# Decoder layer on eight cores: the linear weights' clamp remainder as a third TensorE product, and the weight tables scaled in mid-loop

**Trace summary.** The page is one execution under the profiler, slowest core; times in us unless marked ns, Lnnn a source line. Parts: engine busy times, 40 slices in busy tenths (PEclk is TensorE's granted clock), DMA queues, the critical chain, the costliest instruction groups (busy, mean ns, idle before and its releaser), DMA issues.

```text
span 240.8 us, 7767 instructions; the slowest of 8 cores (239.5 to 240.8 us)
## 1 busy us (share of the span) xinstructions
PE 225.2 (94%) x3358; PEld 186.5 (77%) x3358; DVE 153.4 (64%) x291; ACT 134.7 (56%) x261; POOL 94.7 (39%) x102
## 2 busy tenths in 40 slices
PE   7898989899799988899999999999999999999973
PEld 2686986677578767798899988998889888885461
DVE  2158766146554435848496598856865989655784
ACT  2265525643445504766685756666647665679171
POOL 1115564276553432942522687245543093000001
PEclk9999999999999999999999999999999999999998
DMA  5999495101302026621233040405000000000001
GB/s 118 272 234 219 127 264 193 67 9 41 85 4 64 21 85 203 192 86 39 72 106 89 3 171 4 166 12 175 3 3 3 3 3 0 7 5 4 0 0 38
DMA packets 12277, 19.19 MB, mean 80 GB/s; under 512 B 1239, under 2 KB 10068, under 8 KB 12244
## 3 DMA queue, kind: packets, MB, share of 16 engines
q1 hardware_dynamic: 12244, 18.71, 27.5%
HBM read 18.48 MB, written 0.23 MB: 78 GB/s over the span
## 4 chain that ended last, share of the span: by engine, by line
PE 48%; DVE 7%; ACT 5%; issue 2%; DVEq 0%; ACTq 0%
PE banks L1336 12%; PE banks L156 11%; PE banks L169 10%; PE banks L1358 8%; ACT xa_PB L1514 2%; DVE xa_X L1705 2%; PE banks L1386 2%; PE banks L1374 1%; DVE xa_PB L1640 1%; PE banks L1415 1%; PE banks L1315 1%; PE banks L1440 1%; DVE xa_V L191 1%; ACT L1592 1%; ACT xa_RAW L1546 0%
## 5 line engine op out<-in xcount | busy, mean ns | idle before, releaser
L1514 ACT ACTIVATE xa_PB<-banks,xa_BIA,xa_SCL 125x896 f32<-125x896 f32 x48 | 50.1, 1096 | 32.1 <-PE banks L1336 31.6
L134 POOL TENSOR_TENSOR all_CW<-all_CTX,all_CH 128x500 fp32r<-128x500 f32 x24 | 31.9, 1329 | 55.4 <-ACT all_CH L129 55.2
L1640 DVE TENSOR_SCALAR xa_PB<-xa_PB 125x1792 f32<-125x1792 f32 (+1 forms) x25 | 28.4, 1135 | 28.1 <-ACT xa_PB L1514 28.0
L169 PE MATMUL banks<-all_WVhigh,all_CH 128*125 128x256 f32 x96 | 28.1, 292 | 0.0
L169 PE MATMUL banks<-all_WVlow,all_CH 128*125 128x256 f32 x96 | 27.0, 281 | 0.0
L169 PE MATMUL banks<-all_WVhigh,all_CW 128*125 128x256 f32 x96 | 26.9, 280 | 0.0
L822 ACT ACTIVATE la_PE<-banks,la_NM 112x112 f32<-112x112 f32 x32 | 10.9, 352 | 19.8 <-DVE la_NM L933 19.8
L156 PE MATMUL banks<-all_CH,all_WKhigh 128*128 128x500 f32 x48 | 21.1, 440 | 0.5 <-PEq L466 0.5
L169 PEld LDWEIGHTS banks<-all_WVhigh,all_CH 128*125 128x125 f32 x96 | 17.8, 185 | 2.2 <-issue 1.3
L156 PE MATMUL banks<-all_CW,all_WKhigh 128*128 128x500 f32 x48 | 18.6, 388 | 0.0
L156 PE MATMUL banks<-all_CH,all_WKlow 128*128 128x500 f32 x48 | 18.6, 387 | 0.0
(11 more groups left out here) (240 smaller groups left out, 605.0 us busy)
## 6 DMA issues: line engine op xcount, KB each, us to landing
all_CTX<-in_ctxT SPq DMA_DIRECT2D x12, 500.0 KB, 4.1
xa_RAW<-in_w_gating SPq DMA_DIRECT2D x4, 512.0 KB, 5.5
la_QUT<-in_W_quT SPq DMA_DIRECT2D x4, 384.0 KB, 10.9
la_QUT<-in_W_o SPq DMA_DIRECT2D x3, 512.0 KB, 6.2
xa_RAW<-in_w_linear SPq DMA_DIRECT2D x2, 512.0 KB, 6.0
la_KUA<-in_ku SPq DMA_DIRECT2D x1, 520.0 KB, 7.3
la_WVO<-in_W_qr SPq DMA_DIRECT2D x2, 256.0 KB, 9.2
la_WVO<-in_W_qr SPq DMA_DIRECT2D x4, 128.0 KB, 10.8
```

The lines of the kernel that those rows point to most:

```text
L134: nc.gpsimd.tensor_tensor(self.CW[:, j % 2, kt, :], self.CTX[:, j % 2, kt, :], self.CH[:, j % 2, kt, :], ALU.subtract).then_inc(self.low, 1)
L169: mm = nc.tensor.matmul(v_bank[0:TK, i * H:(i + 1) * H], parts[a][:, j % 2, kt, tokens], self.WV[c][:, kt, :], start=(kt == 0 and a == c), ...
L1514: nc.scalar.activation(PB[:, n % PB_RING, i, :, :], banks[0:TK, 2 * i:2 * i + KT, 0:QW], ACT.Exp, scale=SCL[:, at:at + 1], bias=BIA[:, at: ...
L1640: nc.vector.tensor_scalar(e, e, E_HI, E_LO, ALU.min, ALU.max).then_inc(clipped, 1)
```

**Starting point.**

| what | value |
|---|---|
| runs | 245.87, 242.9, 272.09 us (median 245.87) |
| profiled execution | 242.66 us, span 240.8 us |
| TensorE busy | 225.2 us, 94% of the span |
| VectorE, ScalarE, GpSimd busy | 153.4 us, 134.7 us, 94.7 us |
| granted TensorE clock, mean of a core | 0.997 to 1.000 |
| TensorE's waits for other engines, 160 to 228 us | 1.5 us in four entries |
| output products of the tail (L1433) | 32, the first starts at 232.18 us, the last group of four at 236.94 us and takes 0.64 us |
| doubled table WL8x2 (GpSimd, L1295) | 6.20 us, from 194.47 us |
| VectorE, subtraction of the remainder (L1742) | 4, 0.62 us each, the last 1.04 us from 235.84 us |
| VectorE, start of the weight clamp at 187.02 us to the end of the low keys (L199) at 190.95 us | 3.9 us |
| VectorE, eight-bit rows of the second group (L1705) | 0.41 us, from 228.98 us |
| ScalarE table load (L1592) | 1.28 us, from 228.89 us |

**Reference program.**

```python
def _qdot(x, w, out_dtype=BF16):
    return jnp.dot(x.astype(E4M3), w.astype(E4M3), preferred_element_type=out_dtype)
ff_gate = _qdot(x, w_gating[0])            # 256 -> 1024
gate_value = jax.nn.gelu(ff_gate)
ff1 = _qdot(x, w_gating[1])
activations = gate_value * ff1
outputs = _qdot(activations, w_linear)     # 1024 -> 256
...
x = x + _L0_xattn_ref(_layernorm(x), ctx_2048, mask, ...)
x = x + _L0_ffn_ref(_layernorm(x), w_gating, w_linear)
```

**Patch.** Three things. The remainder is no longer formed by VectorE: the halved value H8 and its clamp C8, both in eight bits and kept for all four half-tiles, go to TensorE as they are, with the weights times 2 and times -2 (new table WL8n). The eight-bit rows X8 are turned by a product with the identity, straight from eight bits into float32, and their widened copy XQ goes. The doubled table is made by GpSimd in step 12 instead of step 19, the new one in step 15. Three filler products (stay_busy) of the second group go too.

```diff
-        WL8, WL8x2 = (sb(n, [P, FT * H], BF16) for n in ("WL8", "WL8x2"))
+        WL8, WL8x2, WL8n = (sb(n, [P, FT * H], BF16) for n in ("WL8", "WL8x2", "WL8n"))
...
-                    if n == 3 * STEPS + 1:
+                    if n == 2 * STEPS:
                         pool.wait_ge(w_ready, LINEAR_PIECES)
                         nc.gpsimd.tensor_scalar(WL8x2[:, :], WL8[:, :], 2.0, None, ALU.mult).then_inc(wx2_ready, 1)
+                    if n == 2 * STEPS + 3:
+                        nc.gpsimd.tensor_scalar(WL8n[:, :], WL8[:, :], -2.0, None, ALU.mult).then_inc(wx2_ready, 1)
...
                 def turn_quantized(g):
-                    pe.wait_ge(delta_step[g], WIDEN + 1)
-                    dst = bank[D_BANK][:, 0:KT * T // 2].bitcast(BF16)
+                    pe.wait_ge(delta_step[g], QUANT + 1)
                     for kt in range(KT):
-                        mm = nc.tensor.transpose(dst[:, kt * T:(kt + 1) * T], XQ[:, kt * P:(kt + 1) * P], IDB[0:T, 0:T])
+                        mm = nc.tensor.matmul(bank[D_BANK][:, kt * T:(kt + 1) * T], X8[:, kt * P:(kt + 1) * P], IDB[0:T, 0:T], start=True, stop=True)
...
-                        for rest, ready, part, weights in ((0, t_ready, T8, WL8), (1, rest_ready, D8, WL8x2)):
-                            if g and half and rest:
-                                stay_busy(3, K_BANK if g == 0 else FF_BANKS[1][0][0])
+                        for step, ready, part, weights in ((0, t_ready, T8, WL8), (1, half_ready, H8, WL8x2), (2, clamped, C8, WL8n)):
                             pe.wait_ge(ready, 2 * g + half + 1)
                             for m in range(half * FT // 2, (half + 1) * FT // 2):
                                 mm = nc.tensor.matmul(bank[Y_BANKS[g]][0:T, 0:H], ff_tile(part[:, 2 * g:2 * g + 2, :], m), weights[:, m * H:(m + 1) * H],
...
                 def half_product(e):
                     act.wait_ge(prod_ready, e + 1)
-                    if e >= 2:
-                        act.wait_ge(rest_ready, e - 1)
-                    else:
-
-                        act.wait_ge(w_top, ALL_PIECES)
-                    nc.scalar.activation(H8[:, e % 2, :], PR_[:, e % 2, :], ACT.Copy, scale=0.5, saturate=False).then_inc(half_ready, 1)
+                    act.wait_ge(w_top, ALL_PIECES)
+                    nc.scalar.activation(H8[:, e, :], PR_[:, e % 2, :], ACT.Copy, scale=0.5, saturate=False).then_inc(half_ready, 1)
...
                 def product_rest(e):
                     dve.wait_ge(half_ready, e + 1)
-                    nc.vector.tensor_scalar(C8[:, e % 2, :], H8[:, e % 2, :], FP8_MAX / 2, -FP8_MAX / 2, ALU.min, ALU.max).then_inc(clamped, 1)
-                    dve.wait_ge(clamped, e + 1)
-                    nc.vector.tensor_tensor(D8[:, e, :], H8[:, e % 2, :], C8[:, e % 2, :], ALU.subtract).then_inc(rest_ready, 1)
+                    nc.vector.tensor_scalar(C8[:, e, :], H8[:, e, :], FP8_MAX / 2, -FP8_MAX / 2, ALU.min, ALU.max, saturate=False).then_inc(clamped, 1)
```

More of the change, by code:

```diff
@@ L1153, in cross_and_feed_forward @@
         X8 = sb("X8", [T, H], FP8)
-        XQ = sb("XQ", [T, H], BF16)
         XB = sb("XB", [P, KT, T], BF16)
@@ L1159, in cross_and_feed_forward @@
         spent = RAW[:, :, :].rearrange("p i n -> p (i n)")
-        C8 = spent[:, 0:FW].bitcast(BF16).rearrange("p (a n) -> p a n", a=2)
-        D8 = sb("D8", [P, 2 * PAIRS, FW], BF16)
-        H8 = spent[:, 2 * FW:2 * FW + FW // 2].bitcast(FP8).rearrange("p (a n) -> p a n", a=2)
+        C8, H8 = (spent[:, i * FW:(i + 1) * FW].bitcast(FP8).rearrange("p (a n) -> p a n", a=4) for i in range(2))
         T8 = sb("T8", [P, 2 * PAIRS, FW], FP8)
@@ L1167, in cross_and_feed_forward @@
         last_up_ready = sem("last_up_ready")
-        t_ready, clamped, rest_ready, wx2_ready, y_done, y_ready, r_ready, last_y_ready, last_r_ready, stored = (
-            sem(s) for s in ("t_ready", "clamped", "rest_ready", "wx2_ready", "y_done", "y_ready", "r_ready", "last_y_ready", "last_r_ready", "stored"))
+        t_ready, clamped, wx2_ready, y_done, y_ready, r_ready, last_y_ready, last_r_ready, stored = (
+            sem(s) for s in ("t_ready", "clamped", "wx2_ready", "y_done", "y_ready", "r_ready", "last_y_ready", "last_r_ready", "stored"))
         FF_BANKS = (((V_BANK, K_BANK), (V_BANK, K_BANK)), ((0, 2), (1, 3)))
@@ L1173, in cross_and_feed_forward @@
         DELTA_BANKS = (D_BANK, 0)
-        READ, STATS, AGGR, CENTER, JOIN, STATS3, AGGR3, QUANT, WIDEN = range(9)
+        READ, STATS, AGGR, CENTER, JOIN, STATS3, AGGR3, QUANT = range(8)
         def spread(engine, b, part):
@@ L1422, in output @@
                         pe.wait_ge(w_ready, LINEAR_PIECES)
-                        pe.wait_ge(wx2_ready, 1)
+                        pe.wait_ge(wx2_ready, 2)
                     pe.wait_ge(gate_ready, 2)
@@ L1433, in output @@
                                 mm = nc.tensor.matmul(bank[Y_BANKS[g]][0:T, 0:H], ff_tile(part[:, 2 * g:2 * g + 2, :], m), weights[:, m * H:(m + 1) * H],
-                                                      start=(m == 0 and not rest), stop=(m == FT - 1 and rest == 1))
+                                                      start=(m == 0 and step == 0), stop=(m == FT - 1 and step == 2))
                     mm.then_inc(y_done, 1)
@@ L1520, in keep_quantized @@
                         act.wait_ge(up_done, 2)
-                    src = bank[D_BANK][:, 0:KT * T // 2].bitcast(BF16)
-                    nc.scalar.activation(XB[:, :, :], src.rearrange("p (k t) -> p k t", k=KT), ACT.Copy).then_inc(xb_ready, 1)
+                    nc.scalar.activation(XB[:, :, :], bank[D_BANK][:, 0:KT * T].rearrange("p (k t) -> p k t", k=KT), ACT.Copy).then_inc(xb_ready, 1)
                 def keep_gate(e):
@@ L1704, in delta @@
                         dve.wait_ge(rstds[g], 2)
-                        last = nc.vector.tensor_scalar(X8[:, :], xg, DM[g][:, 1, 0:1], DR_[g][:, 1:2], ALU.subtract, ALU.mult, saturate=False)
-                    elif step == WIDEN:
                         if g:
                             dve.wait_ge(ff_turned, g)
-                        last = nc.vector.tensor_copy(XQ[:, :], X8[:, :])
+                        last = nc.vector.tensor_scalar(X8[:, :], xg, DM[g][:, 1, 0:1], DR_[g][:, 1:2], ALU.subtract, ALU.mult, saturate=False)
                     last.then_inc(delta_step[g], 1)
@@ L1794, in _ @@
                     if n == 2 * STEPS + 5:
-                        for step in (QUANT, WIDEN):
-                            delta(0, step)
+                        delta(0, QUANT)
                     if n in (3 * STEPS + 2, 3 * STEPS + 4):
@@ L1809, in _ @@
                     delta(1, step)
-                for step in (QUANT, WIDEN):
-                    delta(1, step)
+                delta(1, QUANT)
                 product_rest(0)
```

**Effect.** The edit cost 3.4% of the run time.

The changed kernel took 252.26 us (median of 4 runs, 251.5 to 252.88), the kernel before 244.48 us beside it (median of 4; one of these, 272.09 us, was a slow run, 12% above the fastest, and the ratio leaves it out: the other three took 242.9 to 245.87 us). The ratio is 1.0345 with a 95% interval of 1.0309 to 1.0382: slower by 3.4%, some 8.4 us by this ratio. The profiled execution took 251.5 us, span 249.5 us; the median core's span went from 239.9 to 248.1 us.

The account below looks back on a forecast made before the run. TensorE was taken to bound the stages touched. Terms of 1.2 and 3.0 us for the tables, less 0.1 us for the tail, gave about 4 us on 242.7 us: 247.0 us predicted, range 243.2 to 251.0.

Parts of the forecast that it names:

- the wait at the projection behind the first table: Mid-loop, after the doubling at 166.6 us: TensorE stands perhaps another 0.5 us at the projection behind the low keys.
- the granted clock behind the longest wait: TensorE after its wait for the low keys wanted at 192.44 us: the forecast's sum has no term for the clock.
- the tail gives about 0.1 us: Output products: 48 at 0.107 us, from 232.2 us, end near 237.5 us instead of 237.6, a gain of about 0.1 us.
- GpSimd and VectorE block each other operation by operation: Mid-loop: beside GpSimd's doubling of the weight table, a VectorE operation of 0.41 us took 4.14 us and ended with it.
- the table's old place cost TensorE nothing: Doubled table in its place before the change: what it cost there cost TensorE nothing, so moving it wins nothing back.
- The first table: Doubling after the 166.6 us split, 5.2 to 6.2 us long: delays clip and low keys; TensorE stands about 1 us.
- The second table: After the 184.6 us split: holds the clamp 4 to 5 us, so TensorE waits 2.5 to 3.5 us for low keys.
- A loss over 2%: Whole kernel slower by over 2%: chance 0.33, against 0.64 for within 2% and 0.03 for faster by over 2%.

**Why the prediction was right in kind and too small in size.**

Forecast were 247.0 us, 243.2 to 251.0, from a sum of 4 us; measured were 252.26 us and 8.4 us, above the range. The mechanism was the one forecast. Two steps of the sum failed: the wait at the projection behind the first table, put at half a microsecond at most, was 1.6 us, and the granted clock behind the longest wait was put at nothing and cost 1.5 us.

The main cause: GpSimd's scaling of a whole 128x2048 table is one instruction, on record for 6.22 us, and a VectorE TENSOR_SCALAR from SBUF to SBUF that arrives meanwhile stands until it ends. In the tables' new places these are the clip of the exponentials (5.37 us in place of 1.09) and a weight clamp (5.66 in place of 0.69), and TensorE, which is all but always busy there, waits for the low keys and the normalized rows behind them: 1.4, 1.6 and 3.6 us, 6.6 in sum. After the last of these waits its granted clock is at half, and the next unit (keys and values of one part of the context) loses 1.5 us more. With only the tables' place changed in the old kernel, and nothing of the tail, the time was 251.52 us (3.2% over the kernel before); with the tail's change kept and one table made in the old place it was 243.76 us (ratio 1.0028, interval 0.9994 to 1.0063); with each table cut into eight instructions in the new places it was 242.69 us (ratio 0.9973, interval 0.9942 to 1.0005).

Step by step:

- That the tail gives about 0.1 us: close. The subtraction of 1.04 us left the end of the chain, and TensorE's queue took its place, 48 products in 5.40 us where 32 with a wait took 5.40 us. The gain is nothing within what can be measured: of the two kernels that keep this tail without the delay, one came out 0.3% above the kernel before and one 0.3% below.
- That GpSimd and VectorE block each other operation by operation: right. It was read from a single row of the kernel before, an operation of 0.41 us that took 4.14 us beside the doubled table. With each table cut into eight instructions of 256 columns, as much work for GpSimd, the clip took 1.23 us, 0.14 more than its usual 1.09. The Trainium skill has the rule in "SBUF — State Buffer", section "Who interferes with whom": one pair of ports is shared by the two engines as an exclusive lock; VectorE takes it in its two-port modes, which tensor_scalar can enter, or with two inputs from SBUF against a GpSimd instruction that reads SBUF, and whichever issues first has it for its whole instruction. The trace agrees with that rule in both directions: the split behind the first table took 2.08 us in place of 1.26 while the clip ran.
- That the table's old place cost TensorE nothing: nearly. The kernel before has a wait of 0.4 us shortly behind the table, for a VectorE copy at the end of an unbroken row of work that starts with the held operation. It is gone with only the tables moved away, and gone too with the tail's change and a table left in step 19, though the eight-bit rows still took 4.13 us there. So it took both the table and the old tail's work of VectorE; that the widening copy, which stood next in that row, is the second part was not tried alone.
- The first table, forecast 1 us at the low keys and perhaps 0.5 us at the projection: measured 1.4 and 1.6 us. The instruction was on record for 6.22 us, the upper of the two lengths given, with a VectorE operation still under way when it started; from that operation's end it is 5.23 us, the lower one. And the low keys, put at half a microsecond, take 0.72. The larger miss is the projection. Its rows come at the end of everything that VectorE does in the step (clamp, half clamp, reciprocal, product), which all moved along, two of them stretched beside GpSimd's late splits and spreads (the clamp from 0.92 to 1.44 us, the product from 0.39 to 0.57). So these rows came 5.0 us late, 4.3 us of it from the clip and 0.7 us from these two, and the slack that they had in the kernel before was 2.0 us: 3.0 us for both waits together. The prediction gave that chain half a microsecond without adding it up.
- The second table, forecast 2.5 to 3.5 us: measured 3.6 us, just over the upper end, again with the table on record for 6.22 us, about 1 us of it beside a VectorE operation under way.
- The clock: the step that is missing. The sum counted a wait as its length and nothing behind it. After 3.6 us without work TensorE's granted clock stood at 0.5, and the unit behind took 4.44 in place of 2.97 us (4.1 to 5.3 over the cores). With 13 products that nobody reads made during the wait, which kept its length, it took 2.95 us, and the kernel 250.12 us. The shorter waits of 1.4 and 1.6 us cost no clock: it is 1.00 from 166 to 196 us on all cores. The Trainium skill's "TensorE: Matmul & The Clock Gate", section "What's actually happening", says that the rate follows how busy the array has been of late; that agrees with the filled wait.

So of the forecast 4 us, 1.2 should have been 3.0, 3.0 should have been 3.6, and 1.5 us for the clock was left out, 8.1 us in all. A loss over 2%, which is what came, was given one chance in three.

**What to carry to other kernels.**

Moving work to an engine with idle time is free only if the other engines don't stand behind its instructions; look in the trace for a short operation that takes many times its length beside the moved one, and then ask what waits for the operations that it will meet in the new place. If the work must be there, cut it into short instructions: here the same table in eight pieces cost nothing. And price a wait of TensorE of several microseconds with what follows it, which here was another 40% on most cores (1.5 on 3.6 us).

**What the runs showed of the hardware.**

- A table of 128x2048 in bf16 is on GpSimd's record for 6.20 to 6.22 us as one instruction. In every run that has it whole a VectorE operation was under way when it started and ended about 1 us later, and from that end to the table's end it is 5.2 us on all cores (5.21 to 5.23). In steps 12 and 15 it was a SCALAR_TENSOR_TENSOR that reads two tiles of SBUF, in step 19 the clip. That GpSimd stands for this first microsecond fits all of them, but a table with VectorE idle at its start was not run. In eight instructions of 128x256, with VectorE's operations in between, the stretch is 9.75 and 10.18 us (the shortest piece 0.84 us), and GpSimd's busy time in the whole kernel grows by 7.4 us. For the kernel as a whole it was the cheaper form by about 9 us (ratios 0.9973 and 1.0345 to the kernel before).
- Not all of VectorE's operations stand. Beside the long instruction the reads of the product banks with a tile of SBUF kept their length: in the kernel before the low keys took 0.73 us at 195.37 us, in the midst of the table, as anywhere else. Those that stood for microseconds are TENSOR_SCALAR operations with one SBUF tile in and one out (the eight-bit rows with two values per row besides), here with float32 inputs and outputs in float32 or eight bits.
- The granted clock falls at a different point of the same wait from core to core. On core 5 of the changed kernel it is 0.54 already in the last two microseconds of the wait (windows 196 to 198 us), on core 1 the first product behind the wait is slow, on core 0 the first three key products still run at full rate and those from the fifth on at half. The unit takes 5.20, 4.44 and 4.48 us on these three.
